# Spread, weighing and down product of each expert block put one slot later in the queues of TensorE and VectorE

### Which function is being tuned?

```python
# per batch, after attention and the second layer norm
combine = (one_hot(tki, E) * tkw[..., None]).sum(1)       # weight of each expert for each token
g = silu(einsum('th,eih->tei', h, w_gate))
u = einsum('th,eih->tei', h, w_up)
routed = einsum('tei,ehi->th', g * u * combine[:, :, None], w_down)
shared = silu(h @ sh_gate.T) * (h @ sh_up.T) @ sh_down.T
x = x + gb * (routed + shared)
```

### What was edited?

In the stage's slots and in `feed_last`, the spread and the weighing of block n move from block n's slot to the next, and the down product of block n moves from one slot after to two slots after. The gating of block n gets an explicit wait for the weighing of block n - 2, which read the same buffer of `gated`.

```diff
--- before.py
+++ after.py
@@ -765,6 +765,8 @@
                 e = (BLK + 1) * f + n
                 dve.wait_ge(silu_done, e + 1)
                 dve.wait_ge(up_mm, e + 1)
+                if n >= 2:
+                    dve.wait_ge(inner_done, BLK * f + n - 1)
                 dve.tensor_tensor(gated[:, n % NGATED, :], bank[5], silu_g[:, n % 2, :],
                                   ALU.mult).then_inc(gated_done, 1)
 
@@ -916,8 +918,8 @@
                     if feed and 0 <= n <= BLK:
                         gate_block(b - 1, n)
                     steps(3 * k + 2)
-                    if feed and 0 <= n < BLK:
-                        weigh_block(b - 1, n)
+                    if feed and 1 <= n <= BLK:
+                        weigh_block(b - 1, n - 1)
                 split(b, feed)
                 if feed:
                     add_output(b - 1)
@@ -927,8 +929,8 @@
             def feed_last(f):
                 for n in range(BLK + 1):
                     gate_block(f, n)
-                    if n < BLK:
-                        weigh_block(f, n)
+                    if n >= 1:
+                        weigh_block(f, n - 1)
                 add_output(f)
 
             prepare(0, first=True)
@@ -1177,10 +1179,10 @@
                     if maxima_next and k < NG:
                         lead_scores(b + 1, k, (3,))
                     steps(3 * k + 2)
-                    if feed and 0 <= n < BLK:
-                        spread_block(b - 1, n)
                     if feed and 1 <= n <= BLK:
-                        down_block(b - 1, n - 1)
+                        spread_block(b - 1, n - 1)
+                    if feed and 2 <= n < BLK + 2:
+                        down_block(b - 1, n - 2)
                     if maxima_next and LAG <= k < NG + LAG:
                         turn_maxima(b + 1, k - LAG)
                     if maxima_next and k == NG + LAG:
@@ -1201,10 +1203,11 @@
                 for n in range(BLK + 1):
                     gate_block(f, n)
                     up_block(f, n)
-                    if n < BLK:
-                        spread_block(f, n)
                     if n >= 1:
-                        down_block(f, n - 1)
+                        spread_block(f, n - 1)
+                    if n >= 2:
+                        down_block(f, n - 2)
+                down_block(f, BLK - 1)
                 down_block(f, BLK)
                 turn_output(f)
```

### What does the profiler show before the change?

The page is one execution under the profiler, slowest core; times in us unless marked ns, Lnnn a source line. Parts: engine busy times, 40 slices in busy tenths (PEclk is TensorE's granted clock), DMA queues, the critical chain, the costliest instruction groups (busy, mean ns, idle before and its releaser), DMA issues. The chain is left out here.

```text
span 1376.1 us, 37217 instructions
## 1 busy us (share of the span) xinstructions
PE 1138.9 (83%) x14673; PEld 739.7 (54%) x14724; DVE 724.4 (53%) x1575; ACT 756.0 (55%) x1301; POOL 372.0 (27%) x428
## 2 busy tenths in 40 slices
PE   2556966898779989798798988799897987988898
PEld 1325733675457645575456754576455754566455
DVE  7784278226852377335862268523773358601654
ACT  1574665666447655465546664476554655465322
POOL 5681155014412144012420144111440124200000
PEclk9997998899999999999999999999999999999999
DMA  4520241025002230023200250022300242000000
GB/s 162 121 60 10 68 90 33 12 67 102 22 19 68 42 79 4 20 68 69 55 1 21 67 96 27 19 68 38 76 12 20 68 71 54 1 11 11 0 8 8
DMA packets 73627, 63.62 MB, mean 46 GB/s; under 512 B 23793, under 2 KB 71921, under 8 KB 72305
## 3 DMA queue, kind: packets, MB, share of 16 engines
q1 hardware_dynamic: 73456, 61.17, 18.8%
HBM read 42.14 MB, written 19.01 MB: 44 GB/s over the span
## 5 line engine op out<-in xcount | busy, mean ns | idle before, releaser
L501 ACT CAST copied<-ps 128x512 bf16<-128x512 f32 x512 | 283.7, 589 | 208.5 <-PE ps L1018 103.5
L511 ACT ACTIVATE probs<-ps 128x512 f32<-128x512 f32 x512 | 294.1, 598 | 171.4 <-PE ps L1052 142.4
L427 POOL TENSOR_TENSOR content_op<-q_pc,ownb 128x512 bf16<-128x512 bf16 x128 | 140.6, 1098 | 484.2 <-PE ps L1014 262.9
L1052 PE MATMUL ps<-qrel,rel 128*128 128x32 bf16 x5120 | 210.7, 194 | 0.0
L1052 PEld LDWEIGHTS ps<-qrel,rel 128*128 128x128 bf16 x5120 | 182.4, 103 | 0.0
L1045 PE MATMUL ps<-qst,kst 128*128 128x64 bf16 x2560 | 138.2, 200 | 49.5 <-DMA qst<-max_rows_by_slot 30.6
L431 POOL TENSOR_TENSOR rel_op<-lead,ownb 128x256 bf16<-128x256 bf16 x256 | 178.1, 716 | 0.0
L1045 PEld LDWEIGHTS ps<-qst,kst 128*128 128x128 bf16 x2560 | 104.4, 102 | 110.1 <-issue 70.4
L1068 PE MATMUL ps<-probs,v_ones 128*32 128x256 f32 x2048 | 158.6, 390 | 2.7 <-ACT probs L511 1.7
L755 DVE TENSOR_REDUCE col_max<-ps 128x4 bf16<-128x512 bf16 x128 | 89.2, 697 | 101.7 <-PE ps L966 101.7
L1131 PE MATMUL ps<-probs,wd 128*128 128x512 f32 x272 | 140.8, 598 | 1.7 <-DVE probs L768 1.7
(11 more groups left out here) (172 smaller groups left out, 1577.6 us busy)
## 6 DMA issues: line engine op xcount, KB each, us to landing
qst<-q_pieces SPq DMA_DIRECT2D x96, 64.0 KB
qrel<-q_pieces SPq DMA_DIRECT2D x16, 384.0 KB
qrel<-q_pieces SPq DMA_DIRECT2D x16, 256.0 KB
q_pieces<-q_pc SPq DMA_DIRECT2D x8, 384.0 KB, 4.4
k_pieces<-k_pc SPq DMA_DIRECT2D x8, 384.0 KB, 4.9
q_pieces<-q_even SPq DMA_DIRECT2D x8, 384.0 KB, 3.6
q_pieces<-q_odd SPq DMA_DIRECT2D x8, 384.0 KB, 4.4
k_pieces<-far_pc SPq DMA_DIRECT2D x8, 384.0 KB, 5.5
```

The costliest lines, as they stand in the source:

```text
L427: pool.tensor_tensor(content_op[:, g % 2, :].rearrange("p (h q) -> p h q", q=QG), q_pc[:, 0, QG * g:QG * (g + 1)].unsqueeze(1).broadcast_t ...
L501: act.copy(copied[:, g % NCOPY, kb, :], bank[(KB * g + kb) % NLEAD]).then_inc(scores_copied, 1)
L511: act.activation(probs[:, u % 2, :, q0:q0 + QG], bank[n % NT].rearrange("p (h q) -> p h q", q=QG), ACT.Exp, scale=SCORE_SCALE).then_inc(ex ...
L1052: last = pe.matmul(by_query[:, :, j:j + 2], rel[:, t0:t0 + P], qrel[:, :, q0:q0 + 2], start=False, stop=(j == QG - 2), skip_group_check=True)
```

### How long did it take before?

| | before |
|---|---|
| time, median of 3 | 1383.57 us (1383.1 to 1384.85) |
| profiled execution | 1377.94 us, span 1376.1 us |
| TensorE busy | 1138.9 us (83%) |
| VectorE busy | 724.4 us (53%) |
| ScalarE busy | 756.0 us (55%) |
| TensorE idle before the spread product (L1121), ended by the weighing (L776) | 54.8 us, 27 times |
| TensorE idle before the first score product (L1045), ended by the DMA of the maxima | 30.6 us, 7 times |

### What did the forecast say?

TensorE was taken as the limit in undisturbed slots, so the stage ends decide: 2.3 - 0.9 = 1.4 us in each of six stages, 8.4 us; 1383.6 + 8 = 1391.6 us, predicted as 1391.5 us, range 1387 to 1395.

### What happened to the run time?

Slower: a run takes 0.66% more time than it did.

The changed kernel took 1391.76 us (median of 20 runs, 1384.46 to 1399.44) against 1381.56 us (median of 20 runs, 1377.5 to 1390.35): ratio 1.0066, 95% interval 1.0048 to 1.0085, which is 9 us slower (6.6 to 11.7). The profiled execution took 1391.64 us.

What follows compares the result with a forecast made beforehand.

Steps and rivals of the forecast that it cites:

- The loss at the end: End of each of six middle stages: spread, weighing and down product before the last turn delay the negation about 2.3 us.
- The gain at the start: Slots 1 and 2 of the middle stages: losing a spread and a down product gains up to 1.1 us, likely 0.9.
- The DMA passes this on in full.: End of the middle stages: the negation's delay of about 2.3 us reaches the next attention whole, through memory.
- The last stage and the final feed: Without maxima, they keep TensorE's work; tail about 0.5 us longer, since block 15 is weighed after the last gating.
- The waits for the router's long steps remain as they are.: Middle-stage slots: waits for the router's long VectorE steps, between gating and weighing, stay unchanged; no size given.
- The way to the other side: Weighing no longer follows its gating; if the 12.7 us of waiting saved lay on the path, about 1379 us; faster 0.07.

Runs made afterwards that it cites:

- the end repaired: Changed kernel, but in six middle stages block 15's weighing stands behind the negation, its down product behind the column maxima's turn; 1387.09 us against 1381.04 us, ratio 1.0037.

### Why was the prediction right, and what it had wrong?

The forecast was 1391.5 us (1387 to 1395), the measured time 1391.76 us. Part of that closeness is luck. Two terms were off and partly cancel, and the forecast started from 1383.6 us, 2 us above the 1381.56 us that twenty runs of the kernel before gave: 8 us were forecast on top, 9 us (by the ratio) were measured.

**The main cause.** The change puts weighing and down product of the last block between the last reduction of the maxima and their way through memory, on which the next attention waits. To see it without the clock, both versions were also run with 22 matmuls added in each middle stage, in the three longest waits of TensorE ("filled" below). There the negation came 3.28 us after the start of the last reduction instead of 1.21 us, and the version with the late blocks took 1390.85 us against 1376.67 us. Putting only the last block late into the kernel before, with all others in their old slots, made it 1.18% slower (0.96 to 1.39%), about half of it at a lower clock.

**The loss at the end, forecast at 2.3 us for each of six stages.** Right in kind, 2.07 us in size from the last reduction to the negation. Its two links were seen apart: with the down product of block 15 behind the turn of the column maxima, the negation came after 1.80 us, so that the weighing costs 0.6 us and the down product with its wait 1.5 us. The forecast's own terms add up to 2.43 us (2.35 - 0.14 + 0.22) and not 2.3; the 0.22 us, for one more spread product in slot 17, did not show at the last reduction.

**The gain at the start, forecast at 0.9 us.** 0.88 us were measured in slot 2 of the changed kernel, and 0.90 us at the last reduction of undisturbed stages. Net, 1.17 us for each of six stages, against 1.4 forecast.

**"The DMA passes this on in full."** True for a delay, 6.98 us from the negation to attention against 6.85 us before. Not true the other way: when the negation was put back to 1.21 us with the blocks still late, attention began 7.96 us after it, since TensorE's own end of the stage, with 3.4 to 3.9 us from its last matmul to the first of the next round, had become the last to arrive. Undoing the delay brought 4 us instead of 12; some 7 us of the shortfall stand in this wait.

**The last stage and the final feed, forecast at 0.5 us.** This is the term that was mis-sized. From the start of the last stage to the end the kernel took 3.8 us longer in the filled pair (111.17 to 115.01), and 1.9 and 3.7 us longer against the two traces of the kernel before (113.04, 111.23 and 114.92). The final feed is 0.7 us longer in every trace (46.9 against 46.2), as argued. The last stage was left out: from its last gating to the output it takes 4.93 instead of 3.48 us, since weighing and down product of block 15 stand there too. That makes 2.2 us by the order of the work. The rest is 1.4 to 1.6 us by which already the last gating came later, and it goes with the clock. In all four traces with every block shifted this stage has about 7 us of low clock before its last gating, which comes 59.5 to 59.7 us after the start. Two traces of the kernel before, one of them filled, have about 3.5 us of low clock there and take 58.1 us; the third has 7 us as well, and takes 59.9 us with the old order. Whether the change brings that extra low clock is not shown.

**"The waits for the router's long steps remain as they are."** They do in stages at the full clock, but not in four of six stages of the changed kernel's trace, in its favour. The waits for the choice and the weighing of experts are the longest of a stage, 2.1 and 3.2 us. In the changed kernel the clock fell right after the first of them, in four stages. Two stretches of this trace, with the busy time of each engine, the granted clock, DMA share and GB/s:

```profile
515.30:518.70 3.40, 3.40 (x13) 1.88 (x12) 2.77 (x9) 1.29 (x3) 0.00 (x0) 0.52 0.14 50
...
358.40:361.70 3.30, 3.30 (x13) 1.79 (x11) 2.91 (x5) 1.77 (x3) 0.00 (x0) 0.51 0.10 38
```

At 0.51 to 0.52 of the full rate TensorE is at 1.2 GHz. In the first stretch (a stage of the four) the slow matmuls only used up the wait that was to come: it was 0.30 instead of 3.17 us. In the second (one of the other two) the clock fell a slot later, where TensorE was the limit, and the last reduction came 2.4 us later than in the four (3.5 us in the other such stage). The Trainium skill, TensorE: Matmul & The Clock Gate, Part 1, says that the array is throttled by default and activity releases it; the trace agrees in so far as the full clock was lost behind idle times of 2.1 and 3.2 us here.

The slow stretch had a second effect. The timeline of VectorE and GpSimd in the kernel before:

```profile
516.85 1.04 POOL L427 TENSOR_TENSOR content_op<-q_pc,ownb 128x512 bf16<-128x512 bf16 x1 [4.27 <-PE ps L1018]
516.96 1.08 DVE L877 TENSOR_TENSOR combine_rest<-combine,combine_pc 128x128 f32<-128x128 f32 x1
...
518.65 0.63 DVE L879 TENSOR_TENSOR combine_pc<-combine_rest,combine_pc 128x128 bf16<-128x128 f32 x1
```

and in the changed kernel, with TensorE's spread product behind them:

```profile
519.13 0.29 DVE L879 TENSOR_TENSOR combine_rest<-combine,combine_pc 128x128 f32<-128x128 f32 x1
...
519.72 0.29 DVE L881 TENSOR_TENSOR combine_pc<-combine_rest,combine_pc 128x128 bf16<-128x128 f32 x1
...
520.46 1.04 POOL L427 TENSOR_TENSOR content_op<-q_pc,ownb 128x512 bf16<-128x512 bf16 x1 [5.89 <-PE ps L1020]
...
520.67 0.39 PE L1123 MATMUL ps<-combine_t,sel 96*128 96x512 bf16 x1 [0.30 <-DVE probs L778]
```

The same subtraction on 128 x 128 values takes 1.08 us beside GpSimd's product of the operands, and 0.29 us where GpSimd comes after it, since TensorE, slower, had released it later. The last three steps took 1.45 us less. The Trainium skill, SBUF — State Buffer, Who interferes with whom, says that a VectorE instruction with two SBUF inputs contends with a GpSimd instruction that reads SBUF; the durations agree. With this the reduction of these four stages came 1.5 to 1.8 us early instead of 0.9 us, each against the same stage of the first trace.

Such a stretch is no gift of the change as such. In the second trace of the kernel before the clock fell behind the same wait in three stages, but 0.1 to 0.3 us after its end, where it was 0.5 to 1.1 us in the changed kernel. So the down product and the turn behind it were slow: VectorE waited 1.48 us for that turn instead of 0.5, GpSimd's product then met its last subtraction, and the reduction came 0.4 to 0.5 us late. What decides where the stretch begins is not shown.

The added matmuls took these stretches out of the middle of the stages in both versions. The kernel before gained by it (six stages 544.33 us, against 545.25 and 552.80), the changed kernel hardly (553.25 against 554.00), as four of its stages had gained by the low clock and two had lost. This is why the unfilled pair differs by 9 us and the filled pair by 14 us.

**The accounts.** Filled, from one trace each: six stages 8.9 us, the way to attention 1.3 us, the tail 3.8 us, 14.0 us in all, and 14.2 us between the medians. That they agree so closely is chance: the traced run of the filled kernel before was the slowest of its twelve, and the two traces are only 10.3 us apart. (The parts that the change leaves alone were 3.7 us shorter in the changed kernel's, most of it in the first stage, at 14.1 instead of 21.4 us of low clock.) Unfilled, against the mean of the two traces before: 5.0 + 0.7 + 2.8 = 8.5 us, and 9 us by the ratio.

**The way to the other side.** The forecast's rival was that the saved wait between gating and weighing lies on the path. The saving is real (12.7 us of waiting to none), and bought nothing: undisturbed stages are shorter at the last reduction only by the 0.9 us that slot 2 gives.

**What stays open.** The mean clock over the runs fell from 0.960 to 0.950 with the change. Filling the middle brought it to 0.966 and 0.957, so that about the same distance remains; in the filled traces it lies largely between negation and attention (0.5 us of low clock in six stages against 20 us), behind TensorE's added wait for the weighing. Whether a stage meets the low clock in a given run is not forecast by anything shown here. The kernel with only the down product of block 15 moved behind the turn lost 5.7 us, 3 to 5 us more than its undisturbed stages and its tail account for; its trace has that excess in the first stage and the attention rounds. Low clock is the likely cause, and was not separated.

### What carries over to other kernels?

When work in a software pipeline is shifted by a slot, look at the two ends of the stage, not at its steady slots: what leaves at the start gives back only what the last wait there allows, and at the end ask what short product leaves the stage for a slow path and queue the shifted work behind it, on every engine. Price the drain of the last stage on its own. Trace a kernel twice before a difference of half a per cent is read from single traces: two of the same kernel here differ by 10 us.

### What did the runs show of the hardware?

- With the end repaired, between TensorE's last matmul of a round of its loop and the first of the next there were 3.4 to 3.9 us in which no semaphore that the profile shows was missing (2.75 us, ended by the DMA, on leaving the loop). It is no fixed price: in the changed kernel one round began 3.23 us after the last matmul, when the DMA landed.
- A subtraction of 128 x 128 values on VectorE with two inputs in SBUF took 0.29 us alone and 1.08 us beside GpSimd's product of 1.04 us.
- Twenty-two added matmuls in each of six stages, feeding nothing, made the kernel before 0.33% faster (0.16 to 0.5%): the six stages kept the full clock, where the second trace of the kernel before had up to 9.4 us of low clock in a stage.
- In the changed kernel low clock cost nothing where TensorE would wait anyhow (wait of 3.17 us down to 0.30), and 1.6 and 2.7 us in the two stages where it fell on TensorE as the limit (last reduction at 90.23 and 91.26 us, against 88.6 us undisturbed).
